# Unread TensorE products at four waiting places in the last two steps of a pipelined state-space and two-layer transformer kernel

## The edit

A helper `idle` is added on TensorE. In the steps named in its second argument it waits until the softmax of the last tile of sequence 31 has been computed from the first score bank, and then runs `count` fp32r matmuls, 128 rows of weights by 512 columns, into that bank. Nobody reads the result, and no semaphore is set by them. It is called at four places: 16 products in step 33 after the transposes of `h2`, 5 in step 33 after the transposes of `hn`, 4 in step 33 after the last up product of the hidden layer, and 5 in both step 32 and step 33 ahead of the transposes of `x2`. The code of the loops, in which the step is not a Python integer, stays as it was.

```diff
+        def idle(s, of, count):
+
+            if not (isinstance(s, int) and s in of):
+                return
+            after_tile(pe, p_ready[0], STEPS - 1, TILES - 1)
+            for _ in range(count):
+                nc.tensor.matmul(p_s[0][:, :, :].rearrange("p j c -> p (j c)"), w["wqkv_hi"][:, 1, 0:P], w["wqkv_hi"][:, 1, 0:512],
+                                 start=True, stop=True)
+
         def turn_x2(b, layer):
...
             turn_q(s - 1, 2)
             turn_h2(s - 2)
+            idle(s, (STEPS + 1,), 16)
             after_tile(pe, rot_done[0], s - 1, 3)
...
             turn_hn(s - 2)
+            idle(s, (STEPS + 1,), 5)
             after_tile(pe, rot_done[1], s, 0)
...
             hidden(s - 2, layer, 2, 0)
+            idle(s, (STEPS + 1,), 4)
             turn_scores(s - 1, 3, 0)
...
                 after_step(pe, hn_lo_ready, s - 2)
+            idle(s, (STEPS, STEPS + 1), 5)
             turn_x2(s - 2, layer)
```

## What the kernel has to compute

```python
def _layer(x, wqkv, qs, ksc, wo, lg, lb, w1, b1, w2, b2):
    h = shift_token(x)
    q, k, v = jnp.split(h @ wqkv, 3, axis=-1)
    ...
    o = local_attention(q, k, v)
    x = x + o.transpose(0, 2, 1, 3).reshape(b, n, INNER) @ wo
    h = shift_token(x)
    mu = h.mean(-1, keepdims=True)
    var = h.var(-1, keepdims=True)
    h = (h - mu) / jnp.sqrt(var + 1e-05) * lg + lb
    h = h @ w1 + b1
    a, g = jnp.split(h, 2, axis=-1)
    h = a * jax.nn.gelu(g, approximate=False)
    return x + h @ w2 + b2

x = L0_attn_u                      # 16 x 512 x 128
xn = _layernorm(x, axis=-1)
x = x + _L0_attn_ref(xn, ...) + _L0_ffn_ref(xn, ...)   # the second is two _layer calls
```

## Where the time went without the edit

| | before |
|---|---|
| median of 3 executions | 1402.01 us (1401.1 to 1404.5) |
| the profiled execution, its own time | 1404.44 us |
| its span | 1402.3 us |
| mean granted TensorE clock, share of full speed | 0.972 |
| PE busy | 1300.8 us (93%) |
| DVE busy | 1258.8 us (90%) |
| POOL busy | 1076.1 us (77%) |
| ACT busy | 925.8 us (66%) |
| PE share of the chain that ended last | 73% |

### One profiled run, no edit

One profiled execution on the slowest core, in us unless ns is written; L12 is line 12 of the kernel. 1 busy time (PEld: TensorE's weight loads), 2 busy tenths in 40 slices (PEclk: granted clock), 3 DMA queues, 4 the chain that ended last, 5 costly groups with the idle time before them and its releaser, 6 DMA issues.

```text
span 1402.3 us, 41596 instructions
## 1 busy us (share of the span) xinstructions
PE 1300.8 (93%) x14384; PEld 1065.4 (76%) x14384; DVE 1258.8 (90%) x2438; ACT 925.8 (66%) x1853; POOL 1076.1 (77%) x1236
## 2 busy tenths in 40 slices
PE   2695899999999999999999999999999999999974
PEld 2684688888888878888888888788888888878863
DVE  4535899999999999999999999999999999999972
ACT  2633577667677677777667766776766766767752
POOL 5533788888888888888888888888888888888861
PEclk9857999999999999999999999999999999999997
DMA  7432110101110111101011101111111111111100
GB/s 225 133 91 64 28 29 20 26 19 26 26 22 19 26 26 26 26 20 25 19 28 28 24 21 42 41 41 41 34 40 34 41 30 28 39 41 41 41 17 23
DMA packets 159937, 55.18 MB, mean 39 GB/s; under 512 B 122207, under 2 KB 157065, under 8 KB 159882
## 3 DMA queue, kind: packets, MB, share of 16 engines
q1 hardware_dynamic: 158970, 54.29, 16.1%
q10 hardware_dynamic: 912, 0.17, 0.1%
HBM read 12.49 MB, written 8.39 MB: 15 GB/s over the span
## 4 chain that ended last, share of the span: by engine, by line
PE 73%; DVE 10%; issue 6%; ACT 2%; POOL 1%; DVEq 1%; POOLq 0%; ACTq 0%
PE p_s L1299 7%; PE p_s L1289 6%; PE p_o L1310 4%; PE p_t L1316 4%; PE p_t L1251 4%; PE p_k L1310 4%; DVE rot L1038 3%; PE p_k L1260 3%; PE p_s L1281 2%; PE p_key L1229 2%; PE p_q L1316 2%; PE p_q L1229 2%; PE p_v L1230 2%; PE p_v L1229 2%; PE p_v L1231 2%
## 5 line engine op out<-in xcount | busy, mean ns | idle before, releaser
L787 POOL TENSOR_TENSOR qk_n<-rot 128x1024 f32<-128x1024 f32 x128 | 306.3, 2393 | 9.1 <-DVE rot L1038 8.6
L796 POOL TENSOR_TENSOR qk_n<-qk_n,rn 128x1024 f32<-128x1024 f32 x128 | 244.0, 1907 | 10.0
L804 POOL TENSOR_TENSOR oT_lo<-oT,oT_hi 128x512 fp32r<-128x512 f32 x128 | 164.8, 1289 | 10.6 <-ACT oT_hi L914 10.4
L1069 DVE TENSOR_REDUCE mx<-p_s 128x4 f32<-128x512 f32 x256 | 171.7, 681 | 0.5
L1076 DVE TENSOR_TENSOR below<-p_s,mx 128x512 f32<-128x512 f32 x256 | 169.1, 681 | 1.1
L899 ACT ACTIVATE probs<-p_s 128x512 f32<-128x512 f32 x256 | 145.9, 596 | 30.3 <-PE p_s L1299 23.7
L1038 DVE TENSOR_TENSOR rot<-p_q,turns 128x1024 f32<-128x1024 f32 x128 | 154.7, 1208 | 5.3 <-ACT sq L875 4.5
L1038 DVE TENSOR_TENSOR rot<-p_key,turns 128x1024 f32<-128x1024 f32 x128 | 155.4, 1214 | 1.4 <-POOL qk_n L787 1.3
L1048 DVE TENSOR_REDUCE ss<-sq 128x16 f32<-128x1024 f32 x128 | 155.0, 1211 | 1.0
L1299 PE MATMUL p_s<-ident,below 128*128 128x128 f32 x1024 | 149.2, 273 | 4.9 <-DVE below L1076 4.0
L907 ACT COPY oT<-p_t 128x512 f32<-128x512 f32 x128 | 74.4, 581 | 103.2 <-PE p_t L1316 103.2
(11 more groups left out here) (188 smaller groups left out, 3846.2 us busy)
## 6 DMA issues: line engine op xcount, KB each, us to landing
v_mix<-v_own SPq DMA_DIRECT2D x224, 128.0 KB, 2.7
u<-in_u SPq DMA_DIRECT2D x16, 256.0 KB, 5.3
xT<-xnT SPq DMA_DIRECT2D x32, 128.0 KB, 2.5
first_sums<-u SPq DMA_DIRECT2D x16, 256.0 KB, 2.6
acc<-first_sums SPq DMA_DIRECT2D x16, 256.0 KB, 3.2
out<-acc SPq DMA_DIRECT2D x16, 256.0 KB, 2.7
wqkv_raw<-in_wqkv SPq DMA_DIRECT2D x2, 768.0 KB, 8.9
w_raw<-in_w SPq DMA_DIRECT2D x2, 341.0 KB
```

What stands on the lines that cost most here:

```text
L787: nc.gpsimd.tensor_tensor(qk_n[:, r % 2].rearrange("p a (h d) -> p a h d", h=2), rot[:, 0].rearrange("p a (h d) -> p a h d", h=2), rot_swa ...
L796: nc.gpsimd.tensor_tensor(qk_n[:, r % 2], qk_n[:, r % 2], rn[:, r % 2].unsqueeze(2).to_broadcast([P, 2 * HEADS, DH]), ALU.mult).then_inc(q ...
L804: nc.gpsimd.tensor_tensor(oT_lo[:, :, at], oT[:, r % 2], oT_hi[:, :, at].bitcast(F32), ALU.subtract).then_inc(o_lo_ready, 1)
L1069: nc.vector.tensor_reduce(mx[:, g, :], p_s[g][:, :, :], AX.X, ALU.max).then_inc(max_done[g], 1)
```

## Timing with the edit

The edit hardly moved the run time (-0.33%).

| | before | after |
|---|---|---|
| median of 20 executions each | 1402.93 us (1398.07 to 1411.64) | 1398.95 us (1396.25 to 1403.92) |
| ratio after / before | | 0.9967, 95% interval 0.9955 to 0.9979 |
| the profiled execution, its own time | 1404.44 us | 1403.04 us |
| its span | 1402.3 us | 1401.0 us |
| mean granted TensorE clock | 0.972 | 0.979 |

The change makes the kernel 0.33% faster, 4 us between the medians. The two profiled spans differ by only 1.3 us, and the difference must be split by stage before it is read. In both kernels VectorE marks the stages of the tail, whose start and end it sets. These are the rows of the kernel before, from its timeline of VectorE: the sum x of sequence 30 in step 32, the sum h behind the last output product, `hn_lo` behind the layer norm, and the last two sums.

The account below looks back on a forecast made before the run. One sequence's dependent chain sets the end of the last 35 us, with TensorE mostly waiting at the low clock. Savings of 1.5 + 0.5 + 1.8 = 3.8 us, less 0.3 us, gave 1398.5 us, range 1396.5 to 1401.5.

Parts of the forecast that it names:

- The output product: Last sequence's output product: about eight of twelve matmuls ran slowly; five products fit in the wait and save 1.5 us.
- The layer norm: Transposes of hn: 16 products take 3.8 us in a wait of 5.70 us and save 0.46 us.
- The risk that was priced: Clock stays low through the 16 products: 6.9 us in the 5.70 us wait, about 1404 us; slower had chance 0.07.
- The hidden layer: Its first two thirds: twelve matmuls save 2.3 us, less about 0.5 us waiting for Gelu and the gated product: 1.8 us.
- The 0.3 us taken off for the five products behind the transposes of hn: Half the price if those five run slowly (2.1 us) and hold up the hidden layer.
- The last ten products: After the first two thirds of the hidden layer the clock was high already, so these save nothing.
- the likeliest outcome within 0.3% (0.57 against 0.36): Whole kernel: within 0.3% chance 0.57, faster by over 0.3% (under 1397.8 us) 0.36, slower 0.07.

## Review

### Why the prediction was right

**The main cause.** The kernel is faster because TensorE's granted clock no longer falls in its waits at the very end. In the last two steps only one sequence is left and its dependent chain sets the time. In the stretch from 1370 to 1390 us of the trace the granted clock was 0.67 and 0.51 before and is 1.00 after, and the tail, from the sum x of sequence 30 to the last sum, went from 33.98 to 29.93 us. The same 35 products with 8 columns in place of 512 left the clock low in the layer norm and the hidden layer (9.61 and 13.64 us, as before) and the kernel's time where it was (0.9996 of it, interval 0.9972 to 1.0019). So issuing instructions was not enough; the level of the clock came with products of full width. The stages agree from trace to trace: with both fillings around the layer norm the hidden layer took 11.70 to 11.72 us in three traces, and without them, or with short products, 13.64 to 13.67 us in four and 13.16 us in one. Not separated is whether the columns or the time that they fill count (the 16 short products lasted 2.87 us, the 16 full ones 3.92 us).

**What sets the level.** The clock has two levels in these rows, 1.2 and 2.4 GHz: 512-column products start 0.43 or 0.23 us apart and nothing lasting is in between. In the kernel before it fell behind waits of 1.70 and 0.83 us around four transposes, and again in the 5.70 us wait of the layer norm. That wait began at 1375.50, and the clock was low 0.7 us later, as these stretches of the kernel before show (PEclk is the number before the last two):

```profile
1376.00:1377.00 1.00, 0.00 (x0) 0.00 (x0) 0.85 (x4) 0.12 (x1) 0.00 (x0) 0.60 0.00 0
1377.00:1378.00 1.00, 0.00 (x0) 0.00 (x0) 0.40 (x6) 0.00 (x0) 0.40 (x2) 0.50 0.00 0
```

So the length of that one wait is not what brought it down; the output product, a wait of 1.58 us and four transposes stood just ahead. The 16 products start right behind those transposes, and the clock did not fall. The Trainium skill says in "TensorE: Matmul & The Clock Gate", Part 1 (What's actually happening), that "the default state is throttled, and activity releases the throttle"; this trace agrees, 0.51 in the stretch from 1380 to 1390 us, which holds the end of the long wait, and 1.00 once the waits are filled.

**The output product.** The prediction took eight of twelve matmuls at 0.19 us each, 1.5 us; measured 1.59 us (7.72 to 6.13). With the five products of step 32 taken out it went back to 7.74 us, and no other stage moved by more than 0.01 us. But this term is less certain than it looked: one run with five 8-column products there had a fast output product (6.13 us), and another with the same code up to there did not (7.68 us), 1.55 us apart. The Trainium skill says in the same section of "TensorE: Matmul & The Clock Gate" that the activity window runs freely, so that the number of slow matmuls differs between runs of the same kernel; these two traces agree.

**The layer norm.** Predicted 0.46 us for the four transposes of hn (1.09 to 0.63), measured 0.46 us (9.60 to 9.14). The rest of that stage is ScalarE, VectorE and GpSimd, and it took as long as before. The risk that was priced, 16 products at the low clock running over the wait, did not come: they took 3.92 us and left 2.02 us of the wait. Even without the five products of step 32 the output product had raised the clock again before they began.

**The hidden layer.** Predicted 2.3 us of matmul time, less 0.5 us for new waits, 1.8 us; measured 1.93 us (13.64 to 11.71). The subtraction was right in kind: the chain now goes through Gelu, 0.70 us, and TensorE stands idle for 0.53 us ahead of the next gate product and for 0.35 us more until VectorE's gated product is done. It was somewhat too large: 2.3 less 1.93 leaves 0.35 us of it. The 0.3 us taken off for the five products behind the transposes of hn was not needed, as they ran at the full clock and ended before `hn_lo` was there.

**The last ten products.** Predicted to save nothing. There are nine of them, four behind the last up product and five ahead of the last transposes; the prediction said ten and counted one too many. With these nine removed the tail was 29.99 us against 29.93, so what it said of the places holds.

**The sum.** The terms gave 3.8 us, 3.5 after the deduction; the traces show 4.05 us. The forecast of 1398.5 us compares with a median of 1398.95 us. That the two are only 0.45 us apart is in part luck: the forecast started from a median of three executions of the kernel before, 1402.01 us, and that of 20 is 1402.93 us, so the saving is 4.0 us and not the 3.5 us forecast. The ratio of 0.9967 (0.9955 to 0.9979) is 2.9 to 6.3 us on 1402 us. The steps on mechanism and place held; the errors were in sizes and in one count, the largest the 0.3 us taken off for a delay that did not come, and together they put the likeliest outcome within 0.3% (0.57 against 0.36), while the measured 0.33% lies just past that bound, with an interval that covers both sides.

**Why two traces alone mislead here.** The two profiled spans differ by 1.3 us and not by 4. Over the eight traces of this case the first layer norm began anywhere from 183.7 to 193.4 us, so the first pass, which no kernel here changed, spreads the time by up to 9.7 us. From that point to the sum x of sequence 30 seven traces took 1178.5 to 1178.7 us and one, that of the changed kernel, 1180.2 us, where the clock fell in step 32 ahead of the first added product. For a change of 4 us the stages of the traces say where it comes from, and 20 executions of each kernel that it is there. The variants with a part of the products had 12 executions each, with intervals of about 0.2% to either side, and what is said of the single places rests on one trace of each.

### What to carry to other kernels

In the drain of a software pipeline, where one item's chain sets the end and TensorE waits between short bursts, look at the granted clock by stretch; if it is at the lower level there, unread full-width products in a free bank can hold it up, and each place is worth (time at 1.2 minus time at 2.4 GHz) of the TensorE work behind it on the path, less what ScalarE or VectorE then bound. Start the filling as soon as TensorE falls idle (here the clock was down 0.7 us into a wait), size it to end before the real work is due, and leave out the places where the clock holds by itself or nothing follows (nine of 35 here). Judge it by stage in the traces when the run-to-run spread (13.6 us over 20 executions of the kernel before) is larger than the gain.

### What was not expected of the hardware

- Sixteen products of 8 columns with 128 x 128 weight loads each kept PE busy for 2.87 us of a 5.9 us wait and did not hold the clock: it fell 0.8 us after the first of them began, and the transposes behind them took 1.09 us. With sixteen of 512 columns, 3.92 us, it did not fall (0.63 us).
- The clock fell to the lower level although no single wait ahead of it was longer than 1.70 us: the output product of the kernel before slowed behind waits of 1.70 and 0.83 us with four transposes between them, in all three traces with nothing added in that wait.
- In the 5.70 us wait of the layer norm the clock fell 0.7 us after the wait began, not at its end.
- The time from the first hidden product to the rise of the clock was not the same each time: 5.9 us in the kernel before (1383.94 to 1389.86) and 4.2 us in the changed kernel without the products around the layer norm (1379.04 to 1383.26), with the same matmuls in the same order.
